# Attention scores contracted over 64 rows instead of 128 rows with zeros

**Profile.** One profiled execution on the slowest core, in us unless ns is written; L12 is line 12 of the kernel. 1 busy time (PEld: TensorE's weight loads), 2 busy tenths in 40 slices (PEclk: granted clock), 3 DMA queues, 4 the chain that ended last, 5 costly groups with the idle time before them and its releaser, 6 DMA issues.

```text
span 2106.3 us, 35051 instructions
## 1 busy us (share of the span) xinstructions
PE 1854.3 (88%) x12756; PEld 917.1 (44%) x12756; DVE 1412.4 (67%) x3656; ACT 1174.5 (56%) x1589; POOL 306.0 (15%) x334
## 2 busy tenths in 40 slices
PE   4853968779699999997579999999999999999898
PEld 3753837549233333323223343434333433433355
DVE  4535374473788888802998888888888888881322
ACT  2321413214377677686326677767777777768643
POOL 3034031250420200000030313020202010000000
PEclk9876958769699999999789999999999999999899
DMA  6211212112100000000000000000000000001000
GB/s 261 61 43 45 62 37 66 48 36 64 31 11 12 12 11 12 1 1 1 16 11 12 6 17 6 17 7 12 11 11 11 11 12 6 17 1 35 1 1 20
DMA packets 55879, 55.61 MB, mean 26 GB/s; under 512 B 6192, under 2 KB 51632, under 8 KB 54304
## 3 DMA queue, kind: packets, MB, share of 16 engines
q1 hardware_dynamic: 51104, 42.96, 7.1%
q0 software_dynamic: 4608, 10.43, 1.6%
HBM read 24.99 MB, written 15.40 MB: 19 GB/s over the span
## 4 chain that ended last, share of the span: by engine, by line
PE 76%; DVE 10%; POOL 5%; issue 3%; ACT 3%; DMA 2%; DVEq 0%; SPq 0%; POOLq 0%; ACTq 0%
PE oacc L686 19%; PE st L652 16%; PE sq L672 14%; PE st L923 5%; PE sq L933 5%; PE st L829 3%; DVE mpart L1200 3%; PE misc L672 3%; POOL xs_dram L532 3%; PE misc L622 2%; PE st L655 2%; ACT xT L1020 2%; POOL xn L544 2%; PE sq L839 1%; PE oacc L872 1%
## 5 line engine op out<-in xcount | busy, mean ns | idle before, releaser
L1200 DVE TENSOR_REDUCE mpart<-sq 128x1 f32<-128x512 f32 x972 | 636.1, 686 | 119.1 <-PE sq L672 113.4
L672 PE MATMUL sq<-big 128*128 128x512 bf16 (+3 forms) x1548 | 557.8, 372 | 53.6 <-DVE mpart L1200 35.5
L1020 ACT ACTIVATE big<-st 128x1024 f32<-128x1024 f32 x480 | 430.6, 897 | 283.2 <-PE st L652 162.2
L652 PE MATMUL st<-big 128*128 128x512 bf16 (+3 forms) x1920 | 525.0, 350 | 8.6 <-ACT big L1020 3.4
L686 PE MATMUL oacc<-big 128*32 128x512 f32 (+3 forms) x1920 | 444.0, 541 | 0.0
L686 PE MATMUL oacc<-xT,big 128*32 128x512 f32 (+3 forms) x1920 | 444.0, 541 | 0.0
L1020 ACT ACTIVATE xT<-st 128x1024 f32<-128x1024 f32 x480 | 430.1, 896 | 0.5 <-PE st L655 0.5
L672 PEld LDWEIGHTS sq<-big 128*128 128x128 bf16 x1548 | 146.9, 98 | 461.4 <-DVE mpart L1200 306.4
L1196 DVE CUSTOM_DVE_ANT_0 consts<-sq,mask_row 128x384 bf16<-128x384 f32 (+3 forms) x576 | 267.8, 489 | 47.6 <-PE sq L672 42.2
L652 PEld LDWEIGHTS st<-big 128*128 128x128 bf16 x1920 | 176.2, 98 | 197.1 <-ACT big L1020 53.1
L1099 ACT ACTIVATE y<-st 128x512 f32<-128x512 f32 x124 | 74.1, 597 | 168.2 <-PE st L923 168.2
(11 more groups left out here) (203 smaller groups left out, 1715.6 us busy)
## 6 DMA issues: line engine op xcount, KB each, us to landing
big<-big SPq DMA_DIRECT2D x96, 128.0 KB, 2.5
big<-in_w SPq DMA_DIRECT2D x8, 1024.0 KB, 13.9
y<-xs_dram SPq DMA_DIRECT2D x28, 256.0 KB, 3.1
ys_dram<-big SPq DMA_DIRECT2D x28, 256.0 KB, 2.4
big<-big SPq DMA_DIRECT2D x192, 2.0 KB
xs_dram<-big POOLq DMA_DIRECT2D x1, 1984.0 KB, 13.6
big<-in_moe_w SPq DMA_DIRECT2D x1, 1728.0 KB, 7.9
x<-in_x SPq DMA_DIRECT2D x1, 1024.0 KB, 5.5
```

The costliest lines, as they stand in the source:

```text
L652: m = pe.matmul(o[:, off:512], kT[gpar][:, 2 * a_ + b, tok(j)], qT[gpar][:, a_, 512 * c + off:512 * c + 512], start=True, stop=j < 4 * c)
L672: pe.matmul(o[:, 0:n], qT[gpar][:, h // 2, tok(t)], kT[gpar][:, h, 512 * kc:512 * kc + n], start=True, stop=True).then_inc(sq_done, 1)
L1020: act.activation(probs[s % 2][a_][:, :, off:512], st[a_][:, :, off:512], ACT.Exp)\
L1200: dve.tensor_reduce(m, unit[:, 0:n], AX.X, ALU.max).then_inc(max_done, 1)
```

**Timings so far.**

| what | value |
|---|---|
| time, median of 3 runs | 2107.76 us (2107.71 to 2107.86) |
| profiled execution, span | 2106.3 us |
| TensorE matmul (PE) busy | 1854.3 us, 88% |
| VectorE (DVE) busy | 1412.4 us, 67% |
| ScalarE (ACT) busy | 1174.5 us, 56% |
| GpSimd (POOL) busy | 306.0 us, 15% |
| mean granted TensorE clock | 0.923 of full speed |
| chain that ended last | PE 76%, DVE 10%, POOL 5% |

**Reference program.**

```python
xn = _layernorm(x)
x = x + _L0_attn_ref(xn, ...) + _L0_ffn_ref(xn, ...)     # ffn: 4 rounds, 16 experts, top 1
xn = _layernorm(x)
x = x + _L1_attn_ref(xn, ...) + _L1_ffn_ref(xn, ...)     # ffn: attention, then 4 experts, top 2
...
scores = jnp.einsum('bhtd,bhsd->bhts', q, k) / jnp.sqrt(D)   # D = 8, T = 2048, H = 16
scores = jnp.where(causal, -jnp.inf, scores)
att = softmax(scores); y = jnp.einsum('bhts,bhsd->bhtd', att, v)
```

**Change tried.** Keys get the same layout as queries: two heads share a tile's 128 partitions, 64 rows each. Every score matmul contracts over the 64 rows of its head, in the upper or the lower half. The zeroing of the padding, the staging tiles and their DMAs go, and with them the waits on them; ScalarE copies the turned keys straight to their place. The causal mask, one 128-row matmul on each diagonal tile, becomes two matmuls of 64 rows, of 64 and 128 columns. The constants grow by 192 columns.

```diff
-        qT, kT = [q_operand()], [k_operand()]
+        qT, kT = [q_operand()], [q_operand()]
...
-        kst = [part(512).bitcast(BF16).rearrange("p (a t) -> p a t", a=2) for _ in range(2)]
...
-        def keys_to(sp, g, par, c):
-            sp.wait_ge(turn_read, 8 * g + 2 * c + 1)
-            cols = slice(512 * c, 512 * c + 512)
-            for b in range(2):
-                rows = slice(64 * b, 64 * b + 64)
-                sp.dma_start(kT[par][rows, b:HG:2, cols], kst[c % 2][rows, :, :]).then_inc(k_loaded[c], 16)
...
-            def zero_pad(par):
-
-                for b in range(2):
-
-                    steps.sync()
-                    steps(pool.memset(kT[par][64 * (1 - b):64 * (1 - b) + 64, b:HG:2, :], 0.0))
-                steps.sync()
...
             pool.wait_ge(down_done, NS * LAYERS)
-            zero_pad(1)
-            pool.nop().then_inc(pads_zeroed, 1)
             pool_v(pool, steps, 0, 0, GL)
...
+                rows = [slice(64 * b, 64 * b + 64) for b in range(2)]
                 for b in range(2):
-                    o = st[a_][:, b, :]
-                    m = pe.matmul(o[:, off:512], kT[gpar][:, 2 * a_ + b, tok(j)],
-                                  qT[gpar][:, a_, 512 * c + off:512 * c + 512], start=True, stop=j < 4 * c)
-                    if j >= 4 * c:
-                        m = pe.matmul(o[:, off:off + 128], identb, mask_kq, start=False, stop=True)
+                    m = pe.matmul(st[a_][:, b, off:512], kT[gpar][rows[b], a_, tok(j)],
+                                  qT[gpar][rows[b], a_, 512 * c + off:512 * c + 512], start=True, stop=j < 4 * c)
+                if j >= 4 * c:
+                    for b in range(2):
+                        m = pe.matmul(st[a_][:, b, off:off + 64], eye64[rows[b], 64:192],
+                                      mask64[rows[b], 64:128], start=False, stop=False)
+                    for b in range(2):
+                        m = pe.matmul(st[a_][:, b, off:off + 128], eye64[rows[b], 0:128],
+                                      mask64[rows[b], 0:128], start=False, stop=True)
                 m.then_inc(st_done, 1)
...
-                    pe.wait_ge(k_loaded[c], 32 * (g + 1))
...
-                pe.matmul(o[:, 0:n], qT[gpar][:, h // 2, tok(t)], kT[gpar][:, h, 512 * kc:512 * kc + n],
+                rows = slice(64 * (h % 2), 64 * (h % 2) + 64)
+                pe.matmul(o[:, 0:n], qT[gpar][rows, h // 2, tok(t)], kT[gpar][rows, h // 2, 512 * kc:512 * kc + n],
                           start=True, stop=True).then_inc(sq_done, 1)
...
-            pe.wait_ge(pads_zeroed, 2)
...
-                if kind == "K":
-
-                    need(act, k_loaded[(c - 2) % NCH], 32 * (g + 1) if c >= 2 else 32 * g)
-                    act.activation(kst[c % 2], view, ACT.Copy).then_inc(turn_read, 1)
-                else:
-                    act.activation(qT[gpar][:, :, 512 * c:512 * c + 512], view, ACT.Copy).then_inc(turn_read, 1)
+                to = kT if kind == "K" else qT
+                act.activation(to[gpar][:, :, 512 * c:512 * c + 512], view, ACT.Copy).then_inc(turn_read, 1)
```

More of the change, by code:

```diff
@@ L97 @@
 PACK_TILES = (16, 20, 24)
-CONSTS = dict(ident=128, mask_kq=128, mask_qk=128, before=128, ones=128, cos=NT * D, sin=NT * D,
+CONSTS = dict(ident=128, mask64=128, mask_qk=128, before=128, ones=128, eye64=192, cos=NT * D, sin=NT * D,
               upto=E0 * E0, iota=E0, tiles=NS)
@@ L155, in build @@
         upto = con["upto"].rearrange("p (a b) -> p a b", b=E0)
-        bcon = sb("bcon", [P, 5 * 128], BF16)
-        identb, mask_kq, mask_qk, beforeb, onesb = (bcon[:, 128 * i:128 * i + 128] for i in range(5))
+        bcon = sb("bcon", [P, 5 * 128 + 192], BF16)
+        identb, mask64, mask_qk, beforeb, onesb = (bcon[:, 128 * i:128 * i + 128] for i in range(5))
+        eye64 = bcon[:, 5 * 128:5 * 128 + 192]
         x = sb("x", [P, NT, C])
@@ L199, in q_operand @@
             return part(T).bitcast(BF16).rearrange("p (a t) -> p a t", a=2)
-        def k_operand():
-            return part(2 * T).bitcast(BF16).rearrange("p (h t) -> p h t", h=HG)
-        qT, kT = [q_operand()], [k_operand()]
+        qT, kT = [q_operand()], [q_operand()]
         halves = (big[:, at[0] - 2 * T:at[0] - T], big[:, at[0] - T:at[0]])
         ya_T = halves[0]
-        kst = [part(512).bitcast(BF16).rearrange("p (a t) -> p a t", a=2) for _ in range(2)]
         rest = part(NT * HG * D).rearrange("p (t h d) -> p t h d", h=HG, d=D)
@@ L213, in build @@
         qT.append(q_operand())
-        kT.append(k_operand())
+        kT.append(q_operand())
         vpad = [part(NT * HG * 32).rearrange("p (t h d) -> p t h d", h=HG, d=32) for _ in range(2)]
@@ L297, in build @@
         down_done, down_read = sem("down_done"), sem("down_read")
-        pads_zeroed = sem("pads_zeroed")
+        pads_set = sem("pads_set")
         vpad_set = sem("vpad_set")
@@ L302, in build @@
         turned, turn_read = sem("turned"), sem("turn_read")
-        k_loaded = [sem(f"k_loaded{c}") for c in range(NCH)]
         m_loaded = [sem(f"m_loaded{c}") for c in range(NCH)]
@@ L369, in sp_attention @@
             for s in range(*(part_ or (0, NSTEP))):
[L370 to L376, removed]
+                if gb is not None and s in MAX_AT:
+                    max_to(sp, gb, pb, MAX_AT[s])
                 if ga is not None and s == MAX_LAST_AT:
                     max_to(sp, ga, par, NCH - 1)
-                if gt is not None and s in TURN_NEXT_AT and TURN_NEXT_AT[s][1] == "K":
-                    keys_to(sp, gt, 1 - pb, 0)
         def nxt(ga, par, gb):
@@ L458, in _ @@
                 fill(sp_attention, sp, l, "gather")
-            keys_to(sp, 1, 1, 0)
             bodies(sp, sp_attention, *L0)
@@ L527, in _ @@
             steps(pool.memset(ktok[:, :, :, MROW + 2:OPR], 0.0))
+            steps.sync()
+            pool.nop().then_inc(pads_set, 1)
             pool.wait_ge(slots_zeroed, 16)
@@ L533, in _ @@
                                             xn[:, t, :], None).then_inc(scattered, 16)
-                if l == 1:
-                    pool.wait_ge(kqv_ready, 1)
-                    zero_pad(0)
-                    pool.nop().then_inc(pads_zeroed, 1)
                 if l == LAYERS - 1:
@@ L938, in _ @@
                 if l == 1:
-                    pe.wait_ge(pads_zeroed, 1)
+                    pe.wait_ge(pads_set, 1)
                 for q in range(4):
@@ L1314, in _ @@
             dve.wait_ge(consts_in, 16)
-            dve.tensor_copy(bcon[:, :], consts[:, 0:5 * 128]).then_inc(consts_cast, 1)
+            dve.tensor_copy(bcon[:, :], consts[:, 0:5 * 128 + 192]).then_inc(consts_cast, 1)
             steps(dve.memset(mask_row[:, 0:384], 0.0))
@@ L1568, in constants @@
     put("ident", np.eye(P))
-    put("mask_kq", np.where(r[:, None] > r[None, :], MASKED, 0.0))
+    half = r[:, None] % 64
+    put("mask64", np.where((r[None, :] < 64) | (half + 64 > r[None, :]), MASKED, 0.0))
+    put("eye64", np.arange(192)[None, :] == half + 64)
     put("mask_qk", np.where(r[None, :] > r[:, None], MASKED, 0.0))
```

**After the run.** Faster: a run takes 1.8% less time than it did.

The changed kernel takes 2070.68 us (median of 4 runs, 2068.29 to 2076.82) beside 2107.81 us of the kernel before on the same chip: a ratio of 0.9824, 95% interval 0.9805 to 0.9844. That is 37.1 us faster; 63 us had been forecast. The profiled execution has a span of 2065.9 us, 40.4 us less than the one before.

What follows compares the result with a forecast made beforehand. VectorE, busy 256.7 of 300 us in the attention stretches, was taken as the bound. Some 400 overlapped steps at 0.14 us (56 us) plus 7 us of clears gave 63 us: 2045 us, range 2005 to 2085.

Steps and rivals of the forecast that it cites:

- VectorE sets how much can be won: Attention stretches: VectorE is busy 256.7 of 300 us, so at most 43.3 us, 14%, can be won from TensorE.
- 40 steps at 0.14 us: Overlapped passes: some 400 steps overlap a pass with the next, each winning 0.14 us, 56 us in all.
- A plain step wins 0.08 us, down to about 2.75: Plain attention steps: TensorE sheds about 0.8 us, VectorE ends after about 2.75 us instead of 2.83, winning 0.08 us.
- 0.1 to 0.2 us in a step with transposes and in the diagonal steps: Attention steps with transposes or diagonal tiles: 0.1 to 0.2 us won; with transposes, VectorE still waits for the fourth tile.
- The two clears of 3.5 us on the path, 7 us: Between the last gather and the attention: two clears of 3.5 us go, winning 7 us.
- The staging transfers lie off the path: Staging DMAs of the keys: off the path, so no time was counted for removing them.
- The forecast's rival: Score matmuls run one after the other; doubled mask matmuls cost 23 us, less 7: 2124 us; slower by over 0.2%: 0.08.

**Why the prediction was right, and where it was off.**

The forecast was faster, 2045 us within 2005 to 2085; the measured 2070.7 us is in the range. The main cause of the gain is that score matmuls of neighbouring heads, on the upper and the lower 64 rows, run side by side in the overlapped passes, where TensorE held up the step. With half height in those passes alone, and all padding, staging and waits kept, the kernel took 2046.7 us against 2107.8, a gain of 61.1 us. With all matmuls forced onto the same 64 rows the changed kernel took 2184.0 us, and a pass 113.9 us instead of 105.2. A part of the gain was given back in one pass by a lower TensorE clock: half height there alone made the kernel before 29.4 us slower. With the 6.6 us by which the first stage got shorter without the clears, these add up: -61.1 + 29.4 - 6.6 = -38.3 us, beside the measured -37.1. That they meet so closely is partly luck: in the changed kernel the lost clock cost 23.7 us (243.8 us for the stage, 220.1 where the clock was kept).

A step is a pass's unit of work with four score tiles; a plain step has neither transposes nor diagonal tiles (those that the causal mask cuts).

- "VectorE sets how much can be won": right in kind. A pass went from 110.4 to 105.2 us, 5.2 us, where 40 steps at 0.14 us had been forecast, 5.6 us.
- "A plain step wins 0.08 us, down to about 2.75": the size was wrong. A plain step went from 2.83 to 2.49 us, 0.34. The 2.75 us are four times 0.69, the length of one maximum. Queued ones start some 0.60 us apart, since the next begins before the last has ended: in a plain step after the change they start at 1522.95, about 1523.55, 1524.15 and 1524.75. VectorE is back to back there, at a lower floor than was reckoned.
- "0.1 to 0.2 us in a step with transposes and in the diagonal steps": right for the diagonal steps without transposes, 0.17 us each in the pass that was counted; wrong for the twelve with transposes, 0.03 each. One of them went from 3.28 to 3.36 us. VectorE still waits 0.60 us for the fourth score tile, which comes behind 1 us of weighted sums with only two banks in turn, as was said; but TensorE now also changes between 64-row and 128-row work around the transposes. From the fourth tile to the transposes it takes 0.32 us (1525.01 to 1525.33) instead of 0.23, and from them to the next tile 0.55 instead of 0.44. The Trainium skill (TensorEngine Tiling (Array Packing), Tiling Modes, Key Properties) says that changing the tiling mode drains the engine; the trace agrees, with about 0.2 us for a change and the change back. Too little in one kind of step and too much in the other nearly cancelled; that 5.6 came so near to 5.2 is luck.
- "The two clears of 3.5 us on the path, 7 us": right; the first attention starts 6.6 us earlier, and its copy of the values follows the last gather at once. It started at 551.6 to 553.6 us in the three kernels with the clears that were run and at 545.4 to 549.2 us in the three without.
- "The staging transfers lie off the path": right; with them kept, a pass takes the same 105.15 us.
- The forecast's rival, halves that run one after the other and cost 2124 us, did not hold for the change. Forced, it takes 2184 us, 76 us more than before instead of 16; 31.6 of them stand in the stage that lost its clock, and the other 44 are still more than was priced.
- What the sum left out is the score-only pass that opens the second layer, where no other pass's work fills TensorE (28.3 of 37.0 us busy in its middle stretch before). The step that failed is that the change was priced by the overlapped passes alone, as if 64 rows could only help elsewhere. The granted clock there fell from 1.00 in the middle stretch to 0.57, and to 0.50, the lower level of 1.2 GHz, on either side of it. This pass with the one after it took 243.8 us instead of 224.5; where only the overlapped passes had half height, it took 220.1. In the run with half height there alone, two untouched float32 projections of 128 rows took 1.65 us instead of 0.81, so the lower clock costs the time. Without this loss the forecast of 63 us would have been about 5 us from what the parts measured (61.1 + 6.6). The range held because it was wide, not because this loss was in it.

Why the clock isn't granted stays open. That pairs of matmuls finish sooner is not the reason: with all of them on the same 64 rows, one after the other, the granted clock of that pass was 0.50 to 0.53 too. The Trainium skill (TensorE: Matmul & The Clock Gate, Part 1: The HAM clock gate) says that "activity releases the throttle". How that bears on half height no run shows: with a needless 128-row matmul behind each score tile TensorE was busy for 66.89 of 66.96 us and had 0.61, so busy time in the profile is not a measure of it here.

**What to carry to other kernels.**

When a contraction leaves half of the rows empty, put neighbouring matmuls on different halves: the gain comes from two running at once, so check in the timeline that a merged pair ends within the time of one. Price it only where TensorE holds up the step, with the spacing of queued instructions on the next engine and not their length, and count the changes between 64-row and 128-row work. Then look at the stages in which TensorE is not full: keep the full height there if half of it loses the clock, as here, where half height in the overlapped passes alone is 24 us faster than half height everywhere, though it still clears the padding. The same without the clears was not run.

**What the runs showed of the hardware.**

- With score matmuls of 64 rows in the score-only pass alone its granted clock was 0.50 to 0.52, where 128 rows had 0.67, 1.00 and 0.76. In two stretches of the changed kernel that needless 128-row work kept full (66.89 of 66.96 and 57.79 of 58.04 us busy) it was 0.61 and 0.57.
- A maximum over 128x512 in PSUM lasts 0.68 us alone, but queued ones start 0.60 us apart, so a floor summed from lengths is too high.
- A change from 64-row to 128-row matmuls and back cost some 0.2 us around eight transposes: 0.32 instead of 0.23 us on the way in, 0.55 instead of 0.44 on the way out.
- Two 64x512 matmuls on different halves of the rows end within the 0.39 us of one; on the same half each starts 0.22 us behind the last.
